# Activation transposes by DMA on fp16 halves instead of fp32 transposes on TensorE

### Which function is being tuned?

```python
x = x + L0(x, zX, zY, zR)                      # 5-point stencil and a reaction term
for each of two adapters:                      # weights chosen per batch
    z = relu(x @ down_w[id] + down_b[id])      # 512 -> 128
    y = x + z @ up_w[id] + up_b[id]            # 128 -> 512
    x = x + layernorm(y) * g[id] + b[id]
# last stage, over the 16 batches in order, with state s
h = layernorm(gelu(x @ W1 + b1)) * g1 + be1    # 512 -> 2048
phi = layernorm(h @ W2 + b2) * g2 + be2        # 2048 -> 512
s = (1 - a[l]) * s + a[l] * phi[l]
every 4th batch: s = layernorm(gelu([s, ckpt] @ Wt + bt)) * gt + bet
out[l] = x[l] + s
```

### What does the change do?

- The transposes on TensorE go. Of each token tile ScalarE copies the fp16 hi half, VectorE makes the lo half from the fp32 tile in SBUF and hi, both in token layout into a new tile `hl`, which has two buffers (tile j uses j % 2).
- SP then issues one DMA transpose of both halves (128 x 1024 fp16) into `ft` or `x3t`. D and the first chunk of a batch wait for these transfers. ScalarE's copy of tile j waits until the transfer of tile j-2 has landed.
- SP's program is in order: the four turns of t = 0 come after the next input load and the first adapter's vectors, those of t = 1 ahead of the second adapter's vectors, those of t = 2 after the weights of the next batch's first adapter.
- ("T", 0, j) moves one slot earlier for j = 1 to 3. T leaves the PSUM banks; the relu of D is written in place in PSUM, so the tile `z` goes. Small tiles are packed into one, to no other effect.

```diff
 FRONT = {
-    0: [("T", 0, 0)], 1: [("T", 0, 1)], 2: [("T", 0, 2)], 3: [("T", 0, 3), ("CW", 0), ("XB", 0, 0), ("XG", 0, 0)],
+    0: [("T", 0, 0), ("T", 0, 1)], 1: [("T", 0, 2)], 2: [("T", 0, 3)], 3: [("CW", 0), ("XB", 0, 0), ("XG", 0, 0)],
...
-USES_F = ("T", "D", "U", "CT", "PC", "GT", "ST")
+USES_F = ("D", "U", "CT", "PC", "GT", "ST")
...
-        z = sb("z", [P, D])
+        hl = sb("hl", [P, 2, 2, D], F16)
...
+            def turn(it, t, j):
+
+                m = it.m
+                sp.wait_ge(tlo_done, m * 12 + 4 * t + j + 1)
+                sp.sem_inc(s_turn)
+                dst = x3t if t == 2 else ft
+                if t == 2 and it is PRE:
+                    sp.wait_ge(s_w1l, NT)
+                elif t == 2:
+                    sp.wait_ge(w1_done, m * FC)
+                else:
+                    wait(sp, dn_done, m * 2 + t)
+                sp.sem_inc(s_turn)
+                sp.dma_start_transpose(dst[:, :, :, j * P:(j + 1) * P].rearrange("p u k q -> p (u k) q"),
+                                       hl[:, j % 2].rearrange("p u d -> p (u d)")).then_inc(xt_ld[j % 2], 16)
+
+            def turns(it, t):
+                for j in range(NT):
+                    turn(it, t, j)
...
                 if it.front:
                     load_vec(it.m, 0)
+                    turns(it, 0)
                     load_raw(it.m, 1)
...
                 if it.front:
+                    turns(it, 1)
                     load_vec(it.m, 1)
                 if PREPARE_0 in it.more:
                     load_state()
                 if it.lzero:
                     load_raw(it.m + 1, 0)
+                if it.front:
+                    turns(it, 2)
...
-                    act.wait_ge(tr_done, i + 1)
-                    dst = x3t if t == 2 else ft
...
-                    copy(dst[:, 0, :, j * P:(j + 1) * P], fp[:, bank].rearrange("p (k q) -> p k q", k=NT), thi_done)
+                    if t == 0:
+                        act.wait_ge(l0x, m * NT + j + 1)
+                    else:
+                        act.wait_ge(xn_done, m * 8 + NT * (t - 1) + j + 1)
+                    wait(act, xt_ld[j % 2], 16 * (m * 6 + 2 * t + j // 2))
+                    copy(hl[:, j % 2, 0], x1[:, j] if t == 0 else xr[:, it.par, j], thi_done)
...
-                    stt(dst[:, 1, :, cols], fp[:, bank].rearrange("p (k q) -> p k q", k=NT), 1.0, dst[:, 0, :, cols],
-                        ALU.mult, ALU.subtract, tlo_done)
+                    src = x1[:, j] if t == 0 else xr[:, it.par, j]
+                    stt(hl[:, j % 2, 1], src, 1.0, hl[:, j % 2, 0], ALU.mult, ALU.subtract, tlo_done)
...
                 if c == 0:
-                    pe.wait_ge(tlo_done, l * 12 + 12)
+                    for p in range(2):
+                        pe.wait_ge(xt_ld[p], 16 * (l * 6 + 6))
...
-                if e[0] == "T":
-                    t, j = e[1:]
-                    i = m * 12 + 4 * t + j
-                    if t == 0:
-                        pe.wait_ge(l0x, m * NT + j + 1)
-                    else:
-                        pe.wait_ge(xn_done, m * 8 + NT * (t - 1) + j + 1)
-                    src = x1[:, j] if t == 0 else xr[:, it.par, j]
-                    turn(take(it, e, tlo_done, i + 1), lambda k: src[:, k * P:(k + 1) * P], tr_done)
```

More of the change, by code:

```diff
@@ L155, in build @@
         ident = sb("ident", [P, P])
-        ones = sb("ones", [P, 1])
-        nhalf = sb("nhalf", [P, NT])
-        eps = sb("eps", [P, 1])
         ids = sb("ids", [1, 2, L], I32)
@@ L166, in build @@
         btc = sb("btc", [P, NT])
[L167 to L179, removed]
+        tiny = sb("tiny", [P, 64])
+        mom = tiny[:, 0:8].rearrange("p (j w) -> p j w", w=2)
+        msq, hvar, rh, nhalf = (tiny[:, 8 + 4 * n:12 + 4 * n] for n in range(4))
+        bn, bnp, bng = (tiny[:, 24 + 6 * n:30 + 6 * n] for n in range(3))
+        mv, mvp, mvg = (tiny[:, 42 + 2 * n:44 + 2 * n] for n in range(3))
+        rs, rsp, rsg, ones, eps = (tiny[:, 48 + n:49 + n] for n in range(5))
         phi = ctx.enter_context(nc.psum_tensor("phi", [P, NT, D], F32))
@@ L193, in build @@
         s_sig = sem("s_sig")
-        s_step = sem("s_step")
+        s_step, s_turn = sem("s_step"), sem("s_turn")
         s_w1ld = [sem(f"s_w1ld{k}") for k in range(NT)]
@@ L218, in build @@
         wc_hi, wc_lo = sem("wc_hi"), sem("wc_lo")
-        tr_done, thi_done, tlo_done = sem("tr_done"), sem("thi_done"), sem("tlo_done")
+        thi_done, tlo_done = sem("thi_done"), sem("tlo_done")
+        xt_ld = [sem("xt_ld0"), sem("xt_ld1")]
         dn_done, relu_done, zhi_done, zlo_done = sem("dn_done"), sem("relu_done"), sem("zhi_done"), sem("zlo_done")
@@ L360, in _ @@
                 sp.dma_start(rows[:, n], t.rearrange("(a n) -> a n", a=1).to_broadcast([P, D])).then_inc(s_small, 16)
+            turns(PRE, 0)
             load_x(1, NT)
@@ L365, in _ @@
             load_raw(0, 1)
+            turns(PRE, 1)
             load_vec(0, 1)
             load_raw(1, 0)
+            turns(PRE, 2)
             def load_state():
@@ L443, in event @@
                         pool.wait_ge(xn_done, m * 8 + j + 1)
-                        pool.wait_ge(tr_done, m * 12 + NT + j + 1)
+                        pool.wait_ge(tlo_done, m * 12 + NT + j + 1)
                     pool.wait_ge(vec_ld, (m * 2 + y_ + 1) * 64)
@@ L569, in event @@
                     i = m * 12 + 4 * t + j
-                    act.wait_ge(tr_done, i + 1)
-                    dst = x3t if t == 2 else ft
[L572 to L575, removed]
-                    else:
-                        wait(act, dn_done, m * 2 + t)
-                    copy(dst[:, 0, :, j * P:(j + 1) * P], fp[:, bank].rearrange("p (k q) -> p k q", k=NT), thi_done)
+                    if t == 0:
+                        act.wait_ge(l0x, m * NT + j + 1)
+                    else:
+                        act.wait_ge(xn_done, m * 8 + NT * (t - 1) + j + 1)
+                    wait(act, xt_ld[j % 2], 16 * (m * 6 + 2 * t + j // 2))
+                    copy(hl[:, j % 2, 0], x1[:, j] if t == 0 else xr[:, it.par, j], thi_done)
                 if e[0] == "CW":
@@ L587, in event @@
                     act.wait_ge(vec_ld, (w + 1) * 64)
-                    wait(act, zlo_done, w)
-                    act.activation(z[:, :], fp[:, bank], ACT.Relu, bias=dnb[:, 0:1], scale=1.0 / WS)\
+                    act.activation(fp[:, bank], fp[:, bank], ACT.Relu, bias=dnb[:, 0:1], scale=1.0 / WS)\
                        .then_inc(relu_done, 1)
@@ L592, in event @@
                     wait(act, up_done, w * NT)
-                    copy(zs[:, 0], z[:, :], zhi_done)
+                    copy(zs[:, 0], fp[:, bank], zhi_done)
                 if e[0] == "POST":
@@ L827, in event @@
                     dve.wait_ge(thi_done, i + 1)
-                    dst = x3t if t == 2 else ft
-                    cols = slice(j * P, (j + 1) * P)
-                    stt(dst[:, 1, :, cols], fp[:, bank].rearrange("p (k q) -> p k q", k=NT), 1.0, dst[:, 0, :, cols],
-                        ALU.mult, ALU.subtract, tlo_done)
+                    src = x1[:, j] if t == 0 else xr[:, it.par, j]
+                    stt(hl[:, j % 2, 1], src, 1.0, hl[:, j % 2, 0], ALU.mult, ALU.subtract, tlo_done)
                 if e[0] == "CW":
@@ L838, in event @@
                     dve.wait_ge(zhi_done, w + 1)
-                    stt(zs[:, 1], z[:, :], 1.0, zs[:, 0], ALU.mult, ALU.subtract, zlo_done)
+                    stt(zs[:, 1], fp[:, bank], 1.0, zs[:, 0], ALU.mult, ALU.subtract, zlo_done)
                 if e[0] == "POST":
@@ L847, in event @@
                     wait(dve, rsp_done, i * 3)
-                    aggr(mvp[:, :], bnp[:, :], bnp_done, i + 1, mvp_done)
+                    aggr(mvp, bnp[:, :], bnp_done, i + 1, mvp_done)
                     dve.wait_ge(s1_done, i + 1)
@@ L890, in event @@
                     wait(dve, grs_done, i * 2)
-                    aggr(mvg[:, :], bng[:, :], gbn_done, i + 1, gmv_done)
+                    aggr(mvg, bng[:, :], gbn_done, i + 1, gmv_done)
                     dve.wait_ge(gmv_done, i + 1)
@@ L918, in up @@
                 wait(dve, rsf_done, i * 2)
-                aggr(mv[:, :], bn[:, :], bnf_done, i + 1, mvf_done)
+                aggr(mv, bn[:, :], bnf_done, i + 1, mvf_done)
                 dve.wait_ge(mvf_done, i + 1)
@@ L1085, in event @@
                     w = m * 2 + y_
-                    pe.wait_ge(tlo_done, m * 12 + 4 * y_ + NT)
+                    for p in range(2):
+                        pe.wait_ge(xt_ld[p], 16 * (m * 6 + 2 * y_ + 2))
                     pe.wait_ge(wc_lo, w + 1)
-                    mm3(take(it, e, relu_done, w + 1), lambda u, k: ws[:, u, 0, k * BK:(k + 1) * BK],
+                    mm3(take(it, e, zlo_done, w + 1), lambda u, k: ws[:, u, 0, k * BK:(k + 1) * BK],
                         lambda v, k: ft[:, v, k], ks, dn_done)
@@ L1145, in body @@
                     release[0] = (mom_done, it.l * 4 - 2)
```

(10 more changed lines are left out.)

### What did one profiled run look like?

One profiled execution on the slowest core, in us unless ns is written; L12 is line 12 of the kernel. 1 busy time (PEld: TensorE's weight loads), 2 busy tenths in 40 slices (PEclk: granted clock), 3 DMA queues, 4 the chain that ended last, 5 costly groups with the idle time before them and its releaser, 6 DMA issues. The chain is left out here.

```text
span 2069.3 us, 27614 instructions
## 1 busy us (share of the span) xinstructions
PE 1849.7 (89%) x8692; PEld 884.1 (43%) x8692; DVE 1695.9 (82%) x2454; ACT 796.6 (38%) x1355; POOL 1038.0 (50%) x1089
## 2 busy tenths in 40 slices
PE   2588999999989799999999889999998989999995
PEld 1144444444444344444444444444444434444444
DVE  5879889797988989788887888878797798976746
ACT  2264333333344233433334343344344424443332
POOL 3767464463724557354643556446372464733303
PEclk9789999999999899999999989999998989999997
DMA  8111111102021110211111021110202102010100
GB/s 280 26 56 51 47 56 47 51 26 77 26 67 36 53 45 26 92 32 47 57 47 31 26 68 57 46 52 26 77 26 67 36 25 73 26 57 26 36 6 21
DMA packets 83960, 104.92 MB, mean 51 GB/s; under 512 B 16996, under 2 KB 49764, under 8 KB 81124
## 3 DMA queue, kind: packets, MB, share of 16 engines
q1 hardware_dynamic: 64516, 88.44, 13.4%
q10 hardware_dynamic: 19296, 14.68, 2.2%
HBM read 86.32 MB, written 16.78 MB: 50 GB/s over the span
## 5 line engine op out<-in xcount | busy, mean ns | idle before, releaser
L1048 PE MATMUL phi<-w2s,hs 128*128 128x512 f16 x3072 | 736.3, 389 | 60.8 <-DVE hs L734 60.6
L1016 PE MATMUL hp<-x3t,w1s 128*128 128x512 f16 x3072 | 726.9, 389 | 8.6 <-DVE hsum L757 6.6
L1048 PEld LDWEIGHTS phi<-w2s,hs 128*128 128x128 f16 x3072 | 300.8, 100 | 413.2 <-DVE hs L734 78.9
L1016 PEld LDWEIGHTS hp<-x3t,w1s 128*128 128x128 f16 x3072 | 307.1, 100 | 394.0 <-issue 39.3
L547 ACT ACTIVATE hp<-hp,b1c 128x512 f32<-128x512 f32 x256 | 169.5, 662 | 792.5 <-PE hp L1016 792.5
L734 DVE SCALAR_TENSOR_TENSOR hs<-hp,hs 128x512 f16<-128x512 f32 x256 | 175.3, 685 | 109.6 <-ACT sq L555 53.8
L418 POOL TENSOR_TENSOR rs<-mv,eps 128x1 f32<-128x1 f32 x128 | 24.4, 190 | 389.0 <-DVE mv L739 389.0
L766 DVE TENSOR_TENSOR hsum<-hsum,sq 128x512 f32<-128x512 f32 x240 | 199.1, 830 | 0.0
L555 ACT ACTIVATE sq<-hp 128x512 f32<-128x512 f32 x256 | 152.9, 597 | 117.5 <-DVE hsum L766 117.5
L734 DVE SCALAR_TENSOR_TENSOR xr<-y,rs,xr 128x512 f32<-128x512 f32 x128 | 194.8, 1522 | 4.0 <-POOL rs L418 4.0
L757 DVE TENSOR_TENSOR hsum<-hp,hsum 128x512 f32<-128x512 f32 x240 | 162.6, 677 | 0.0
(11 more groups left out here) (106 smaller groups left out, 2379.3 us busy)
## 6 DMA issues: line engine op xcount, KB each, us to landing
xin<-in_x SPq DMA_DIRECT2D x16, 1024.0 KB
out<-xr SPq DMA_DIRECT2D x52, 256.0 KB, 3.5
wraw<-in_L_cond_W SPq DMA_DIRECT2D x32, 256.0 KB, 3.0
wtr<-in_L_cond_Wt ACTq DMA_DIRECT2D x32, 256.0 KB, 2.9
xin<-in_x SPq DMA_DIRECT2D x32, 252.0 KB
wraw<-in_L_cond_down_w SPq DMA_DIRECT2D x16, 256.0 KB, 2.9
wraw<-in_L_cond_up_w SPq DMA_DIRECT2D x16, 256.0 KB, 3.1
vec<-in_L_cond_up_b SPq DMA_DIRECT2D x16, 256.0 KB, 3.9
```

Source lines behind the costliest of these rows:

```text
L1016: last = pe.matmul(out_, lhs(u, a), rhs(v, b), start=(q == 0 and t == 0), stop=(q == n - 1 and t == 2))
L1048: last = pe.matmul(phi[:, j], hs[:, c % 2, u, j * P:(j + 1) * P], w2s[:, v, c], start=(c == 0 and t == 0), stop=(c == FC - 1 and t == 2))
```

### How long did it take before?

| | |
|---|---|
| time, median of 2 | 2074.01 us (2070.44 to 2077.58) |
| span of the profiled execution | 2069.3 us |
| TensorE matmul busy | 1849.7 us (89%) |
| VectorE busy | 1695.9 us (82%) |
| ScalarE busy | 796.6 us (38%) |
| GpSimd busy | 1038.0 us (50%) |
| queue q1 (SP's transfers) | 88.44 MB, 13.4% of the 16 DMA engines' span |

### What happened to the run time?

Change in run time: +5.7%.

| | before | after |
|---|---|---|
| time, median of 2 | 2074.01 us | 2186.18 us (2183.94 to 2188.43) |
| span of the profiled execution | 2069.3 us | 2186.6 us |
| TensorE busy | 1849.7 us | 1783.1 us |
| VectorE busy | 1695.9 us | 1738.7 us |
| queue q1 | 88.44 MB, 13.4% | 138.80 MB, 24.8% |

The ratio is 1.0571, 95% interval 1.0438 to 1.0703: the kernel became slower by 112 us.

What follows compares the result with a forecast made beforehand. The prediction took TensorE (89% busy) and VectorE (82%) to bound the kernel together where the change acts. Its sum was 2074 - 48 + 109 + 20 = 2155, rounded to 2150 us, range 2035 to 2320.

Steps and rivals of the forecast that it cites:

- The boundary: Handover between batches: two transposing transfers in series, guessed 5 us each, start the next batch 6.8 us later, 16 times: +109 us.
- the second subtraction: Batch end: VectorE's subtraction at about 951.5 us, from which the two transfers in series were counted to 962.8 us.
- The strongest way to the other side: Boundary +61 us with 3.5 us landings, nearly all TensorE's 125 us kept: about 2015 us; faster by over 2%: chance 0.16.
- The saving of TensorE: 768 fp32 transposes leave TensorE, 125 us busy; much turns into waits for VectorE, 3 us a batch kept: -48 us.
- The lo step from SBUF: VectorE's lo step reads two SBUF operands instead of PSUM: 0.2 to 0.3 us more for 192, about 50 us.
- Waits elsewhere: First transposes behind the 1.25 MB input load in SP's order, second adapter's vectors behind its four turns: about +20 us.

### Why was the prediction right in its total, and which of its terms were not?

The main cause: the last tile of an activation now reaches its product through a DMA transfer that takes 3.1 us from the start of its issue to its landing, and at two places of each batch no work is left to hide it: before the second down projection and before the next batch's first chunk. TensorE stands idle there, and afterwards it runs at its lower clock level for a while. The ladder of runs shows it. Ratios to the kernel before, with the rest of the change kept (the earlier slot, the relu in PSUM):

| transposed by DMA | ratio | step, x 2070 us |
|---|---|---|
| none | 0.9806 | -40 us |
| t = 0 (first activation) | 0.9894 | +18 us |
| t = 0, 1 | 1.0168 | +57 us |
| t = 0, 1, 2 (the change) | 1.0571 | +83 us |

So DMA transposes cost 158 us, of which the two late activations are 140, and the rest of the change gives 40 back. The ratios have intervals of 0.004 to each side, that of the change 0.013, so the steps are good to 12 us and the last to 29; the traces bear out the two late ones. With the transposes of the third activation alone put back on TensorE the boundary interval (from the last gelu of a batch to the first of the next) returned from 24.4 to 19.0 us, 81 us in 15 batches; with those of the second as well the interval of the second down projection fell from 12.8 to 9.0, 56 us. A step holds all that a DMA transpose brings with it: the landing, the waits for a free buffer, the dearer lo step (VectorE's subtraction of the fp16 half) and the clock, less what TensorE is relieved of. At the boundary TensorE's idle time grew by 6.0 us a batch and its busy time at the lower level by 2.8.

- **The boundary.** The prediction had two transfers in series at the end of each batch, 6.8 us a batch, +109 us. The place is right: +5.4 us a batch, +81 us. The guess of 5 us for a transposing transfer of 256 KB was too large: it lands in 3.1, about as a plain store (3.6). With that number and nothing else changed the same sum gives 3.0 us a batch, too little, so a part was missing, too. Series is not all of it: with four buffers instead of two, so that ScalarE waits for no transfer there, the interval fell only from 24.4 to 22.6 us and the time from 2186 to 2159. The rest is SP's issue (1.23 us for each transpose, one after another), the last landing, and the lower clock level of TensorE after its idle time, which the prediction did not have: the granted clock around one boundary in the middle of the run was 0.52, before 0.86 to 0.91. The starting point was early as well: the second subtraction, taken at 951.5 us, starts at 951.93 in the trace of the kernel before.
- **The strongest way to the other side** took the landing as a store's, 3.5 us, and came to 2015 us. The landing was in fact even shorter, and the time was still 2186, since TensorE's relief, the other half of that case, was not worth what it needed.
- **The saving of TensorE.** The prediction kept 3 us a batch, -48 us, of 125 us (which is 7.8 us a batch, not 7.4; the sum does not use it). This term failed. Leaving out three of four transposes in the kernel before took 45 us off TensorE's busy time and 8 us (ratio 0.9964) off the end. TensorE's 89% did not mean that it set the pace everywhere. Part of the relief went to the clock: TensorE was then busy at its lower level for 208 us instead of 184. That VectorE, at 82%, takes over in most slots is how I read the rest; it was not tested by itself, though 70 us more of VectorE's busy time cost 45 (below). That the sum still came out near is luck, and due to a gain that the prediction did not see at all: three of the four tiles of the first activation come a slot earlier, so their last lo step no longer stands ahead of the weights' lo step, for which the first down projection waits. TensorE's idle time ahead of the down projections fell by 15 us and their busy time by 16, the interval of the first one from 12.0 to 9.8 us (-31 us), and it stayed there with every transpose back on TensorE. The other 9 of the 40 us stay open; with every transpose back on TensorE the boundary interval is 18.3 us instead of 19.0, some 10 us in 15 batches. The relu in place in PSUM, which also shortens a lo step from 980 to 690 ns, was not run apart from the earlier slot.
- **The lo step from SBUF.** Predicted 0.2 to 0.3 us more for each of 192; measured 0.48 us more for the 128 of the second and third activation (682 to 1166 ns) and 0.19 for the 64 of the first (868). Done in the kernel before, with the transposes left on TensorE, reading the lo step's operand from SBUF raised VectorE's busy time by 70 us (1695.9 to 1765.6) and the time by 45 (ratio 1.0227; GpSimd also waited for the lo step in that run, as it does in the changed kernel); the prediction had this cost inside the saving's loss. It stretched the second down projection's interval by 1.2 us but the boundary's by 0.2. How much of the 57 us of the second activation is this step and how much the landing was not separated by a run; in the trace the product starts 1.3 to 2.1 us a batch after all but the transfer is ready, so the landing by itself cost about 27 us in the 16 batches (an estimate from these times), and what the clock lost by it comes on top.
- **Waits elsewhere.** The prediction gave +20 us to them. The interval of the second down projection alone grew by 3.6 us a batch, +55 us, and not for the reason named (the adapter's vectors behind the transposes in SP's program): in a batch in the middle of the run those add 0.8 us after the matmuls. TensorE waits 3.61 us there, until the last transfer has landed, and its next 12 matmuls take 4.45 us instead of 2.75 (over 4 us in 7 of 16 batches, before in 1), at the lower of its two clock levels for most of them (weight loads 0.43 us apart). The first activation's transfers cost 20 us in the third interval of the batches and part of the 15 us before the first gelu. Here, too, the reason named (they stand behind the input load) was not it: with this activation alone on DMA, SP issues its first transpose at 968.02 us, 8.9 us after it issued the last load ahead of it and 0.2 us after the lo step. The last landing comes 2 to 5 us before its product starts, in all batches but the first. What costs is the buffer: ScalarE waits 1.70 us for the transfer of the first tile before it can copy the third, and its copy for the MLP stands behind that.

The total, 2150 us forecast and 2186 measured, was right in sign and near in size, with a boundary term too large by 28 us, other waits too small by 55 (75 us for the first and second activation where 20 were given), and a saving put down to the wrong cause. That the errors of the first two terms have opposite signs is luck.

The Trainium skill, page "VectorE: DVE Perf Modes", section "The three transpose paths", lists 390 ns on TensorE and 1309 ns by DMA for one 128 x 128 bf16 block. The order agrees with this case, where four fp32 blocks take 0.60 us of TensorE and the transfer of eight fp16 blocks lands in 3.1 us. The Trainium skill, page "DMA: Bandwidth & Descriptors", section "Rules for kernel authors", advises to issue a DMA early and wait on its semaphore late; in this case the first activation, whose last transfer lands 2 to 5 us before its product starts (in all batches but the first), cost 18 us, and the third, with no time to spare, 83.

### What carries over to other kernels?

Before work is moved from an engine to DMA, look at the last tile of each group: if its consumer stands right behind it, issue and landing are paid in full every time, however short the engine's own work was. If the activation's tiles share few buffers, the wait for a free one costs even where the product has time. Test the worth of the relief by leaving the work out of the old kernel; here 45 us of busy time were worth 8. And where a change also moves events, run it with the main part undone, since the gain may be there: here that kernel is the fastest, 2025 us.

### What did the runs show of the hardware?

- SP's issue of one DMA transpose of 128 x 1024 fp16 from SBUF to SBUF takes 1.23 us (1231 ns at the least), that of a plain 256 KB load 0.36 to 0.38 us. Four in a row are 4.9 us of SP.
- The transposes hold the DMA engines longer than plain transfers. Queue q1 went from 13.4% of 2069.3 us (277 us) for 88.44 MB to 24.8% of 2186.6 us (542 us) for 138.80 MB: 50.36 MB in 265 us, 190 GB/s, where the plain ones had 319. The Trainium skill, page "Advanced Engine Details and Errata", section "X-Bar Transpose (TRN2)", has 350 to 400 GB/s; the measurement differs and decides here.
- TensorE's granted clock fell with the idle time: 0.52 from 1133 to 1149 us, around a batch boundary of the kernel after, and 0.92 over its whole span, where the runs of the kernel before have 0.945 to 0.952. Twelve matmuls of 128x512 that took 2.75 us took 4.45 after 3.61 us of idle time.
- The lo step from SBUF takes 680 to 700 ns while GpSimd stands idle and mostly 1.5 to 1.75 us beside GpSimd's steps of 1 us and more (1.52 us at 1088.03, beside two that run from 1087.52 to 1089.60). From PSUM, in the kernel before, the same step took 673 to 693 ns, whether GpSimd was busy or not.
